# Slot-mixture logits with their bias inside the product, and gates with a masked maximum and ScalarE biases

## The edit

In the layer-0 mixture the bias becomes part of the product: each normalised token sums to zero over its 128 numbers, so row 127 of `phiT` is subtracted from the others and replaced by the bias, and row 127 of `XT` is set to ones. In the dispatch VectorE reads the first quarter's maxima from PSUM and subtracts them; ScalarE copies the other three quarters out of PSUM. In the combine ScalarE copies without a bias, VectorE takes a running maximum of pairs from three PSUM banks, the sums go to GpSimd but for the last step, which TensorE does by accumulating, the reciprocal stays in PSUM, and the products of a group follow its normalised quarters one by one. In the gates GpSimd adds a large number to the loaded maxima where the key is late, and ScalarE takes the exponential head by head with the gate as its bias; VectorE's exponent step and the mask after the exponential go.

```diff
...
+        parts["late"] = np.where(p[:, None] > p[None], -NEG, 0.0)
...
             def _(pool):
-                def subtract(b, s, q):
-                    wait(pool, max_done, count(b, 4, q + 1))
-                    pool.tensor_tensor(quarter(s, q), quarter(s, q), bcast_in(mx[:, s, q, :], PER),
-                                       ALU.subtract).then_inc(sub_done, 1)
...
+                def subtract(b, q):
+                    wait(pool, max_done, 3 * b + q)
+                    part = by_expert(quarter(b, q))
+                    pool.tensor_tensor(part, part, bcast_in(mx[:, b % 2, q, :], PER), ALU.subtract).then_inc(sub_done, 1)
+
...
+                def logits(b, q):
+                    wait(pe, xnt_done, b + 1)
+                    if q == 0:
+                        wait(pe, first_sub, b)
+                    else:
+                        wait(pe, ev_done, 3 * b + (0, 0, -1, 1)[q])
+                    nc.tensor.matmul(L[q][:, :], tile_of(XT, b), phiX[:, q * 512:(q + 1) * 512],
                                      start=True, stop=True).then_inc(l_mm, 1)
...
             def _(dve):
-                def add_max(b, s, q):
-                    wait(dve, tail_mm, count(b, 4, -4))
-                    wait(dve, l_mm, count(b, 4, q + 1))
-                    part = slice(q * 512, (q + 1) * 512)
-                    nc.vector.tensor_tensor(Z[:, s, part], L[q % 2][:, :], phi_b[:, part], ALU.add).then_inc(add_done, 1)
-                    wait(dve, add_done, count(b, 4, q + 1))
-                    nc.vector.tensor_reduce(mx[:, s, q, :], quarter(s, q), AXX, ALU.max).then_inc(max_done, 1)
-
...
+                def first_quarter(b):
+                    wait(dve, l_mm, 4 * b + 1)
+                    nc.vector.tensor_reduce(mx[:, b % 2, 0, :], by_expert(L[0][:, :]), AXX, ALU.max).then_inc(first_max, 1)
+                    wait(dve, first_max, b + 1)
+                    wait(dve, tail_mm, 4 * b - 7)
+                    nc.vector.tensor_tensor(by_expert(quarter(b, 0)), by_expert(L[0][:, :]),
+                                            bcast_in(mx[:, b % 2, 0, :], PER), ALU.subtract).then_inc(first_sub, 1)
+
+                def maxima(b, q):
+                    wait(dve, ev_done, 3 * b + q)
+                    nc.vector.tensor_reduce(mx[:, b % 2, q, :], by_expert(quarter(b, q)), AXX,
+                                            ALU.max).then_inc(max_done, 1)
+
...
             @block.scalar
...
+                def copy_normed(b):
+                    wait(act, xnt_mm, b + 1)
+                    nc.scalar.copy(tile_of(XT, b)[0:P - 1, :], T[0:P - 1, 0:P]).then_inc(xnt_done, 1)
+
...
+                def evict(b, q):
+                    wait(act, tail_mm, 4 * b - 7 + q)
+                    wait(act, l_mm, 4 * b + q + 1)
+                    nc.scalar.copy(quarter(b, q), L[q][:, :]).then_inc(ev_done, 1)
+
+                def exps(b, q):
+                    if q == 0:
+                        wait(act, first_sub, b + 1)
+                    else:
+                        wait(act, sub_done, 3 * b + q)
+                    nc.scalar.activation(quarter(b, q), quarter(b, q), ACT.Exp).then_inc(exp_done, 1)
+                copy_normed(0)
+                for b in range(NB):
+                    evict(b, 1)
+                    exps(b, 0)
+                    if b + 1 < NB:
+                        copy_normed(b + 1)
+                    evict(b, 2)
+                    exps(b, 1)
+                    evict(b, 3)
+                    keep(b)
+                    exps(b, 2)
+                    exps(b, 3)
...
+def fold_bias(nc, sems, d, phiX, last, XT, zero):
+
+    phi_in, row_in, minus_done = sems(3)
+    with nc.Block() as block:
+        @block.sync
+        def _(sp):
+            sp.dma_start(phiX[:, :], d["l0f_phiT"]).then_inc(phi_in, 16)
+            sp.dma_start(last[:, :], d["l0f_phiT"][P - 1:P].to_broadcast([P, SLOTS])).then_inc(phi_in, 16)
+            sp.wait_ge(minus_done, 1)
+            sp.dma_start(phiX[P - 1:P, :], d["l0f_phi_b"].rearrange("(a n) -> a n", a=1)).then_inc(row_in, 16)
+            sp.wait_ge(row_in, 16)
+
+        @block.gpsimd
+        def _(pool):
+            pool.memset(XT[:, :], 1.0)
+
+        @block.vector
+        def _(dve):
+            nc.vector.memset(zero[:, :], 0.0)
+            dve.wait_ge(phi_in, 32)
+            nc.vector.tensor_tensor(phiX[:, :], phiX[:, :], last[:, :], ALU.subtract).then_inc(minus_done, 1)
+    sems.clear()
...
-        L = [ps("L0"), ps("L1")]
+        L = [ps("L0"), ps("L1"), ps("L2")]
...
                 def logits(g, q):
-                    wait(pe, ev_done, 8 * g + q - 1)
+                    user = 8 * g + q - 3
+                    if user >= 0:
+                        if user % 8 == 0:
+                            wait(pe, ev_done, user + 1)
+                        else:
+                            wait(pe, pair_done, 7 * (user // 8) + user % 8)
                     for c in (2 * q, 2 * q + 1):
-                        mm = nc.tensor.matmul(L[q % 2][:, (c % 2) * TOK:(c % 2 + 1) * TOK], phiT[:, c * P:(c + 1) * P],
+                        mm = nc.tensor.matmul(bank(g, q)[:, c % 2, :], phiX[:, c * P:(c + 1) * P],
                                               XT[:, g * TOK:(g + 1) * TOK], start=True, stop=True)
                     mm.then_inc(l_mm, 1)
...
+                    for c in range(2):
+                        mm = nc.tensor.matmul(QS[:, 0:TOK], C.quad, add2[:, c, :], start=(c == 0), stop=(c == 1))
+                    mm.then_inc(qs_mm, 1)
+
...
                 for g in range(GROUPS + 2):
+                    if 2 <= g:
+                        quad(g - 2)
                     for q in range(8):
                         if g < GROUPS:
                             logits(g, q)
-                        if g >= 2 and q == 0:
-                            quad(g - 2)
-                    if g >= 2:
-                        combine(g - 2, 0, range(CH))
-                        combine(g - 2, 1, range(CH // 2))
+                        if g >= 2 and q >= 4:
+                            combine(g - 2, q - 4)
                     if g < GROUPS:
...
-                    for c in (2 * q, 2 * q + 1):
-                        ins = nc.scalar.activation(Z[:, g % RING, c, :], L[q % 2][:, (c % 2) * TOK:(c % 2 + 1) * TOK],
-                                                   ACT.Identity, bias=phi_col[:, c:c + 1])
-                    ins.then_inc(ev_done, 1)
+                    nc.scalar.copy(pair(g, q), bank(g, q)).then_inc(ev_done, 1)
...
                         if g < GROUPS:
                             evict(g, q)
-                        if g > 0 and q in (2, 4, 6, 7):
-                            exps(g - 1, (2, 4, 6, 7).index(q))
+                        if g > 0 and q in (1, 3, 4, 5):
+                            exps(g - 1, (1, 3, 4, 5).index(q))
...
+                def pair_max(g, q):
+                    wait(dve, ev_done, 8 * g + q + 1)
+                    wait(dve, pair_done, 7 * g + q - 1)
+                    nc.vector.tensor_tensor(top[:, :, :], bank(g, q), pair(g, 0) if q == 1 else top[:, :, :],
+                                            ALU.max).then_inc(pair_done, 1)
+
+                def group_max(g):
+                    wait(dve, pair_done, 7 * g + 7)
                     wait(dve, qm_mm, g - 1)
-                    nc.vector.tensor_tensor(most[:, g % 2, :], top2[:, 0, :], top2[:, 1, :], ALU.max).then_inc(max_done, 1)
+                    nc.vector.tensor_tensor(most[:, g % 2, :], top[:, 0, :], top[:, 1, :], ALU.max).then_inc(max_done, 1)
 
...
                 def invert(g):
                     wait(dve, qs_mm, g + 1)
-                    nc.vector.reciprocal(inverse[:, :], QS[:, 0:TOK]).then_inc(inv_done, 1)
+                    nc.vector.reciprocal(QS[:, 0:TOK], QS[:, 0:TOK]).then_inc(inv_done, 1)
                     wait(dve, inv_done, g + 1)
 
                 def normalise(g, i):
-                    nc.vector.tensor_tensor(piece(g, i), piece(g, i), bcast_mid(inverse[:, :], 4),
+                    nc.vector.tensor_tensor(piece(g, i), piece(g, i), bcast_mid(QS[:, 0:TOK], 4),
                                             ALU.mult).then_inc(w_done, 1)
...
                 for g in range(GROUPS + 3):
@@ -1281,14 +1297,14 @@
                             add_x(g - 3, h)
                     if 2 <= g < GROUPS + 2:
                         invert(g - 2)
-                        for i in range(4):
-                            normalise(g - 2, i)
+                    for q in range(1, 8):
+                        if g < GROUPS:
+                            pair_max(g, q)
+                        if 2 <= g < GROUPS + 2 and q <= 4:
+                            normalise(g - 2, q - 1)
                     if g < GROUPS:
-                        max_first(g)
-                        max_rest(g)
+                        group_max(g)
                         max_rows(g)
...
-                def sum_first(g, i):
```

(176 more changed lines are left out.)

98 lines of the change are left out of this document (30 added, 68 removed).

## The computation

```python
logits = (einsum('tzd,ed->tze', layernorm(x), phi_w) + phi_b).reshape(t, z, n, p)
D = softmax(logits, axis=3)        # over the 32 slots of an expert
C = softmax(logits, axis=2)        # over the 64 experts
X_tilde = clip(einsum('tznp,tzd->npd', D, layernorm(x)), -33000.0, 65000.0)
X_tilde = tanh(layernorm(X_tilde))
Y_tilde = einsum('npd,ndH->npH', X_tilde, expert_w) + expert_b[:, None, :]
Y = einsum('tznp,npH->tzH', C, Y_tilde)
```

```python
csum = cumsum(log_sigmoid(ftilde), axis=-1)
Dtilde = where(tril, csum[..., :, None] - csum[..., None, :], -inf) + itilde[..., None, :]
max_d = max(Dtilde, axis=-1, keepdims=True)
D = exp(Dtilde - max_d)
Ctilde = einsum('bhid,bhjd->bhij', qh, kh) * D / TAU
maxit = maximum(abs(sum(Ctilde, axis=-1, keepdims=True)), exp(-max_d))
Htilde = einsum('bhij,bhjd->bhid', Ctilde, vh) / (maxit + 1e-06)
```

## Baseline

| | |
|---|---|
| median of 3 runs | 5007.74 us (5003.48 to 5016.55) |
| profiled execution | 4999.0 us, span 4997.1 us |
| busy over the span | PE 72%, DVE 63%, ACT 48%, POOL 43% |
| dispatch (L1015 to L1098) | first logits' bias added at 590.9 us, last at 920.0 us |
| combine (L1147 to L1303) | first eviction at 958.7 us, last normalise at 1394.9 us |
| gates (L3303 to L3422) | first exponent at 4108.9 us, last at 4304.4 us |

### Its profile

How to read it: one execution, slowest core, us unless ns; L and a number is a source line. 1 busy time by engine, 2 the same in 40 slices (tenths; PEclk the granted TensorE clock), 3 DMA queues, 4 the chain that set the end, 5 groups by cost and what they waited for, 6 DMA issues and landing times. The chain is left out here.

```text
span 4997.1 us, 90315 instructions
## 1 busy us (share of the span) xinstructions
PE 3581.9 (72%) x28501; PEld 2648.4 (53%) x28501; DVE 3131.3 (63%) x5955; ACT 2404.7 (48%) x9569; POOL 2159.8 (43%) x2543
## 2 busy tenths in 40 slices
PE   7969677676679799971989223763999947369356
PEld 5646344465568577761656212563777723146356
DVE  6847588699957455557978622333666649878412
ACT  6959422344324477760469200221677722169235
POOL 3544288567634222221745054353232216545253
PEclk8979899888889899995989656886999969779578
DMA  6024100100000000000000510465000013120057
GB/s 82 2 38 57 31 1 1 42 1 1 1 11 2 21 4 4 4 2 3 3 13 10 92 40 29 138 191 163 1 0 0 0 43 105 44 42 2 13 196 253
DMA packets 365314, 210.42 MB, mean 42 GB/s; under 512 B 216339, under 2 KB 337452, under 8 KB 363668
## 3 DMA queue, kind: packets, MB, share of 16 engines
q1 hardware_dynamic: 351396, 180.67, 14.4%
q0 software_dynamic: 13568, 25.41, 1.5%
HBM read 156.40 MB, written 54.30 MB: 42 GB/s over the span
## 5 line engine op out<-in xcount | busy, mean ns | idle before, releaser
L2024 POOL TENSOR_TENSOR l1x_Sx<-l1x_Sx,l1x_sm 128x512 f32<-128x512 f32 x128 | 133.5, 1043 | 376.4 <-DVE l1x_sm L2167 376.4
L2024 POOL TENSOR_TENSOR l3a_Sx<-l3a_Sx,l3a_sm 128x512 f32<-128x512 f32 x128 | 133.5, 1043 | 353.5 <-DVE l3a_sm L2167 353.5
L2948 POOL DMA_INDIRECT l2f_results<-l2f_b_ys,l2f_b_xb x160 | 155.3, 971 | 217.3 <-DVE l2f_b_ys L2936 167.8
L1297 POOL TENSOR_TENSOR l0f_c_Z<-l0f_c_Z,l0f_c_shiftT 128x1024 f32<-128x1024 f32 x64 | 178.5, 2818 | 157.9 <-ACT l0f_c_shiftT L1219 157.9
L1175 PE MATMUL l0f_c_Y<-l0f_val,l0f_c_Z 128*128 128x128 f32 x1024 | 156.3, 325 | 113.7 <-DVE l0f_c_Z L1271 113.7
L1175 PEld LDWEIGHTS l0f_c_Y<-l0f_val,l0f_c_Z 128*128 128x128 f32 x1024 | 152.1, 240 | 120.2 <-DVE l0f_c_Z L1271 120.2
L2226 ACT ACTIVATE l3a_Sx<-l3a_Sx,l3a_nmx 128x128 f32<-128x128 f32 x512 | 199.2, 393 | 17.6 <-DVE l3a_nmx L2161 17.4
L2226 ACT ACTIVATE l1x_Sx<-l1x_Sx,l1x_nmx 128x128 f32<-128x128 f32 x512 | 200.1, 401 | 14.5 <-DVE l1x_nmx L2161 14.5
L1028 PE MATMUL l0f_acc<-l0f_d_xk,l0f_d_Z 128*128 128x128 f32 x1024 | 144.9, 285 | 82.9 <-POOL l0f_d_Z L995 82.6
L1028 PEld LDWEIGHTS l0f_acc<-l0f_d_xk,l0f_d_Z 128*128 128x128 f32 x1024 | 124.1, 191 | 149.5 <-POOL l0f_d_Z L995 148.8
L1098 ACT ACTIVATE l0f_d_Z<-l0f_d_Z 128x512 f32<-128x512 f32 x128 | 80.6, 630 | 242.2 <-POOL l0f_d_Z L990 242.2
(11 more groups left out here) (712 smaller groups left out, 12361.3 us busy)
## 6 DMA issues: line engine op xcount, KB each, us to landing
l3f_b_W<-in_l3f_we SPq DMA_DIRECT2D x72, 514.0 KB
l2f_b_W<-in_l2f_w SPq DMA_DIRECT2D x160, 192.0 KB
l3x_Mb<-l3x_dram_max SPq DMA_DIRECT2D x32, 512.0 KB, 3.4
l2f_sorted<-l2f_blank SPq DMA_DIRECT2D x1, 10400.0 KB, 58.6
l2f_b_xb<-l2f_sorted SPq DMA_DIRECT2D x40, 260.0 KB
l2f_o_y<-l2f_results SPq DMA_DIRECT2D x8, 1024.0 KB, 5.3
l3f_sorted<-l3f_blank SPq DMA_DIRECT2D x1, 4680.0 KB
l3f_b_xb<-l3f_sorted SPq DMA_DIRECT2D x18, 260.0 KB
```

Of the source, the lines that this page charges most:

```text
L1297: pool.tensor_tensor(piece(g, i), piece(g, i), bcast_mid(shiftT[:, g % 2, :], 4), ALU.subtract).then_inc(sub_done, 1)
L2024: pool.tensor_tensor(quad(Sx, s, q), quad(Sx, s, q), bcast_in(sm[:, s, 4 * q:4 * q + 4], P), ALU.mult).then_inc(w_done, 1)
L2948: pool.indirect_dma_start(Ys[:, :], bass.IndirectOffsetOnAxis(slot(j)[:, P:P + 1].bitcast(I32), 0), ys[:, j % 4, :], None, bounds_check=NB ...
```

## A guess before measuring

VectorE was taken to bound the dispatch, combine and gates; savings of 45, 115 and about 35 us, less about 5 for the bias, were put together at 190 us; forecast 4825 us, range 4775 to 4885 us.

## Timing with the edit

The edit saved 4.5% of the run time.

The changed kernel takes 4782.94 us (median of 4 runs, 4776.19 to 4793.43), the kernel before 5005.61 us (median of 4 runs). The ratio is 0.9553, with a 95% interval of 0.9529 to 0.9578: 223 us less.

The account below looks back on a forecast made before the run.

Parts of the forecast that it names:

- the factor now comes from PSUM: Combine: normalise, 3108 ns with both operands in SBUF beside GpSimd, reads its factor from PSUM; L1239 takes 1251 ns.
- the pair maxima: Combine: they too read from PSUM; L1056, with a PSUM operand, stays at 659 ns beside a busy GpSimd.
- The group of 18.5 to 19 us: Combine: time per 256 tokens, from 26.3 us; about 7 us saved sixteen times, 115 us.
- the exposed chain of maxima: Combine: the chain of maxima stays exposed and adds about 2 us a group.
- Dispatch: Slot dispatch: VectorE loses four additions, GpSimd one of eight passes; 10.5 us a block becomes 9 to 9.2, 45 us saved.
- Gates: Gates: L3381, 146 us, leaves VectorE; 6.3 us a block becomes 4.4 to 5.2, about 35 us saved.
- The chain of load, mask and eight exponentials: Gates: strongest way to end slower, a serial chain of about 9 us a block, 80 us more; chance of slower 0.03.
- Folding the bias: Layer-0 mixture: folding the bias costs one subtraction and one short transfer, about 5 us.

## Review

### Why the prediction was right on the time, and where its reasons were wrong

The forecast was 4825 us, within 4775 to 4885; measured were 4783 us, 223 us less than before, where the terms had summed to 190 and the forecast stood for 183.

**Main cause, shown: half of the gain, 111 us, is the combine's VectorE no longer colliding with GpSimd.** Before, its normalisation and the first step of its tree of maxima (maxima taken pairwise) read two SBUF tensors each while GpSimd read SBUF too, and the normalisation took 3108 ns for work that takes 1212. With the factor read from PSUM and the maxima taken by steps with one SBUF operand, and nothing else of the change, a group of 256 tokens took 18.82 us in place of 26.05, no longer than with all of the change (19.08), and the kernel 4884.65 us in place of the 5000.51 us beside it. VectorE's own work hardly fell: at undisturbed durations (1.22 us for 1024 numbers) the old steps sum to 4.9 for the normalisation, 1.8 for the reciprocal, 4.8 for the tree, 2.3 for the sums and 1.0 for the rest, about 14.8 us a group; the groups of the new ones sum to 222 us over 16, 13.9 us.

The Trainium skill's page "SBUF — State Buffer", section "Who interferes with whom", states the rule: a VectorE instruction with two SBUF inputs contends with a GpSimd one that reads SBUF, one with at most one such input, outside the two-port modes, does not, and the loser waits for the whole instruction. The traces of the combine agree: in the kernel before, the 60 of 64 normalisations that ran beside a GpSimd step took 3.36 us at the median, 2.1 us over the 1.22 us of the other four, close to one GpSimd pass (2363 ns); with the factor in PSUM the 60 beside GpSimd took 1.22 us, and the one-operand reductions left GpSimd's passes at 2368 ns.

**The step "the factor now comes from PSUM" was right but only half of it.** The prediction read the collision off the normalisation, 1.9 us times four a group, and named the pair maxima in passing. With the factor alone in PSUM the normalisation fell to 1216 ns, and the second and third steps of the tree of maxima rose from 1251 and 1352 to 2965 and 3122 ns, since they now met GpSimd: 22.4 us a group, 63 us less in all. With all of the change but the factor back in SBUF the group took 21.5 us. Either collision by itself keeps a third to a half of the loss.

**The group of 18.5 to 19 us** that the prediction added up came out at 19.08 on average, and at about 19.5 in the middle groups, though two terms were off; that it lies so near is in part luck. GpSimd's pass of 1024 numbers takes 2363 ns, not twice 1048, so it needs 18 us a group, not 16, and GpSimd, not TensorE at 16 to 18, had become the busiest engine (127 of 140 us). And the exposed chain of maxima held a collision of its own: the last maximum, 256 numbers from two SBUF operands, waited for GpSimd and took 1599 ns. As a one-operand reduction it took 700 ns, and the group 18.44 us.

**Dispatch: right direction, wrong reason.** The sum had it at 9 to 9.2 us a block because VectorE loses four additions and GpSimd one pass; it came to 8.49 us, 62 us saved and not 45. With the bias in the product and ScalarE's copies, but GpSimd's eight passes, two PSUM banks and TensorE's old order, a block of 128 tokens took 10.42 us (10.47 before): taking the additions off VectorE bought nothing by itself. The third bank and logits made two quarters ahead, put in together, then brought it to 8.78 us, 50 us in all, and dropping the eighth pass to 8.49 us, 10 us. With the old order and two banks busy sums did not set the pace, as no engine was busy for more than 280 of 336 us; TensorE's queue did, standing for 78 us in front of products whose quarter was not normalised, with the next logits behind them. With the new order, three banks and eight passes GpSimd's sum did, 279 of 286 us. Whether the new order and the third bank alone, with the additions left on VectorE, would do as much was not tried.

**Gates: the term was mis-sized, 51 us for 35.** The exponents left VectorE (its 146 us of L3381, at 638 ns each though the median was 274) and take ScalarE 388 ns each. The 4.4 to 5.2 us a block that were forecast held: the products with the scores run from 3944.2 to 4089.2, two to a block, 4.7 us a block. What was too careful was to count only the slow end of that range. The chain of load, mask and eight exponentials that was feared at 9 us a block did not set the pace. Here too a collision stood in the kernel before: the 192 exponent steps that met no GpSimd step took 274 ns, the 64 that ran beside one 1729 ns on average, an estimated 93 us more in sum (64 x 1.455). But this step reads one SBUF tensor and a column of gates, so counting SBUF tensors would not have found it; why it collided all the same, no run shows. How much of the 51 us is this collision ended and how much is work moved was not tried apart.

**Folding the bias** was put at 5 us, for which no row was given; no run resolves it. The first step on logits came 1.6 us later than before, while over all kernels, with the fold or without, it lies between 590.9 and 603.4 us.

### What to carry to other kernels

Ask of each VectorE step that runs beside GpSimd how many of its tensors lie in SBUF; a factor left in PSUM, or a reduction in place of a pairwise maximum, can be worth more than less work. Compare the step's durations beside GpSimd and away from it as well, as a step with one SBUF tensor, the gates' exponent, collided too (1729 against 274 ns). Remove all such collisions of a loop at once, as ending one alone can bring the next step into its place. Where an in-order engine waits for a late operand, look at what is queued behind: another bank and an issue order further ahead may pay more than lighter work on the busiest engine.

### What the runs showed that was not expected

- A collision moves: ending one at 3108 ns raised two other steps to some 3000 ns.
- A slower instruction made the kernel faster: a reduction over 2048 numbers, strided by 256, took 3.8 us, and two of them with a short one 8.2 us for a tree worth 4.8 us, yet the kernel took 4884.65 us with them (5000.51 us for the kernel before beside it) and 4950.81 us with the tree (5013.58 us beside it).
- GpSimd's price depends on the operation: the gates' mask as an addition took 2366 ns, as a multiplication of the same shape before 2001 ns, and the other multiplication of that shape beside it 1898 ns.
- Another collision seems to have grown: in the dispatch VectorE's scaling of the tokens (one SBUF tensor and two columns) took 346 ns in the two cases where it met no GpSimd step, and in the 30 others 590 ns on average before and 1083 ns in the changed kernel.
- TensorE's granted clock in the combine was 0.84 before, a mean of spells at 2.4 and at 1.2 GHz, with idle spells of 7 us a group behind the normalisation, at the end of each of which it stood at 1.2 GHz. It was 0.99 of full speed (2.4 GHz) in the run with the factor in PSUM and reductions, where those spells are gone but for the last two groups. The products of the combine, 325 ns each before (275 ns at 2.4 GHz, 423 ns at 1.2 GHz, where a third of them ran), took 279 ns there. So part of a stall's price is paid by the products after it. The two rows, before and in that run:

```profile
L1175 PE MATMUL l0f_c_Y<-l0f_val,l0f_c_Z 128*128 128x128 f32 x1024 | 156.3, 325 | 113.7 <-DVE l0f_c_Z L1271 113.7
```

```profile
L1174 PE MATMUL l0f_c_Y<-l0f_val,l0f_c_Z 128*128 128x128 f32 x1024 | 122.5, 279 | 13.0 <-DVE l0f_c_Z L1268 13.0
```
